# Four products in one split group, tiles written out, and a new order of remainders

**Trace summary.** How to read it: one execution, slowest core, us unless ns; L and a number is a source line. 1 busy time by engine, 2 the same in 40 slices (tenths; PEclk the granted TensorE clock), 3 DMA queues, 4 the chain that set the end, 5 groups by cost and what they waited for, 6 DMA issues and landing times.

```text
span 2237.2 us, 26822 instructions
## 1 busy us (share of the span) xinstructions
PE 2144.6 (96%) x8428; PEld 1437.1 (64%) x8428; DVE 1885.7 (84%) x1950; ACT 1587.1 (71%) x1816; POOL 1873.5 (84%) x1052
## 2 busy tenths in 40 slices
PE   0799999999999999999999999999999999999999
PEld 0466666666666666666666666666666666666665
DVE  1688889988888888988888888888889888898882
ACT  1677777777777777777777777776777777777663
POOL 7798888988898888988889888898888877777773
PEclk9899999999999999999999999999999999999999
DMA  3566776767666766667766677667766677666662
GB/s 78 140 151 164 168 160 147 159 162 175 151 145 150 179 160 151 147 159 168 164 144 150 162 166 171 138 151 169 177 142 152 150 167 172 141 152 140 146 140 57
DMA packets 113199, 339.40 MB, mean 152 GB/s; under 512 B 22641, under 2 KB 23409, under 8 KB 110130
## 3 DMA queue, kind: packets, MB, share of 16 engines
q0 software_dynamic: 47360, 226.53, 50.5%
q1 hardware_dynamic: 65714, 111.22, 15.5%
HBM read 11.56 MB, written 0.00 MB: 5 GB/s over the span
## 4 chain that ended last, share of the span: by engine, by line
PE 87%; DMA 8%; POOL 3%; issue 2%; ACT 1%; DVE 0%; POOLq 0%; SPq 0%
PE acc L416 18%; PE acc L424 18%; PE acc L417 18%; PE misc L407 17%; DMA minus<-sums 7%; PE ybank L402 5%; PE acc L482 4%; POOL emb L289 1%; PE misc L468 1%; PE misc L490 1%; PE misc L460 1%; PE ybank L382 1%; POOL low L313 1%; PE misc L382 0%; POOL emb L301 0%
## 5 line engine op out<-in xcount | busy, mean ns | idle before, releaser
L313 POOL TENSOR_TENSOR low<-raw,high 128x1024 fp32r<-128x1024 f32 (+1 forms) x512 | 1415.3, 2768 | 146.5 <-PE acc L424 108.4
L560 ACT CAST high<-raw 128x1024 fp32r<-128x1024 f32 (+1 forms) x512 | 565.2, 1151 | 311.1 <-DVE raw L644 305.4
L644 DVE TENSOR_TENSOR raw<-ybank,xr 128x1024 f32<-128x1024 f32 (+1 forms) x512 | 671.3, 1353 | 12.2 <-DMA xr<-xr 4.3
L416 PE MATMUL acc<-high,w2h 128*128 128x512 f32 x1152 | 516.5, 448 | 0.0
L644 DVE TENSOR_TENSOR sums<-ybank,xr 128x1536 f32<-128x1536 f32 x256 | 447.8, 1749 | 46.6 <-DMA minus<-sums 43.2
L407 PE MATMUL misc<-whole,w1t 128*128 128x512 f32 x1024 | 484.8, 596 | 0.0
L417 PE MATMUL acc<-high,w2l 128*128 128x512 f32 x1152 | 454.5, 395 | 0.0
L558 ACT ACTIVATE minus<-sums 128x1536 fp32r<-128x1536 f32 x256 | 381.5, 1490 | 3.6 <-PE acc L424 0.5
L648 DVE TENSOR_TENSOR whole<-ybank,bsb 128x512 f32<-128x512 f32 x512 | 328.8, 683 | 60.9 <-ACT bsb L578 56.8
L307 POOL DMA_DIRECT2D minus<-sums x256 | 282.1, 1102 | 113.0 <-PE acc L417 107.0
L424 PE MATMUL acc<-low,w2h 128*128 128x512 f32 x1152 | 355.4, 416 | 7.5 <-issue 7.5
(11 more groups left out here) (75 smaller groups left out, 1858.4 us busy)
## 6 DMA issues: line engine op xcount, KB each, us to landing
minus<-sums POOLq DMA_DIRECT2D x256, 768.0 KB, 6.8
xr<-xr SPq DMA_DIRECT2D x128, 224.0 KB
xr<-xr SPq DMA_DIRECT2D x128, 192.0 KB
xr<-xr SPq DMA_DIRECT2D x128, 160.0 KB, 2.5
emb<-neg POOLq DMA_DIRECT2D x16, 1024.0 KB, 6.7
xr<-xr SPq DMA_DIRECT2D x128, 96.0 KB, 2.4
xr<-xr SPq DMA_DIRECT2D x128, 64.0 KB
emb<-land SPq DMA_DIRECT2D x7, 1024.0 KB, 4.4
```

What stands on the lines that cost most here:

```text
L313: nc.gpsimd.tensor_tensor(rest_of(k), product_of(k), round_of(k).bitcast(F32), ALU.subtract)\
L416: nc.tensor.matmul(psum, weights[:, w, :], round_of(k)[:, i, :], start=first and i == 0, stop=False)
L560: nc.scalar.copy(round_of(k), product_of(k)).then_inc(s_round[k], 1)
L644: nc.vector.tensor_tensor(product_of(k), y, x, ALU.mult).then_inc(s_product[k], 1)
```

**Timings so far.**

- time, median of 3 runs: 2239.61 us (2239.58 to 2240.22)
- profiled execution: its own time, its span: 2239.01 us, 2237.2 us
- TensorE matmul busy: 2144.6 us (96%)
- VectorE busy: 1885.7 us (84%)
- GpSimd busy: 1873.5 us (84%)
- ScalarE busy: 1587.1 us (71%)
- DMA queue that the adding DMAs and gathers use: 226.53 MB, 50.5% of 16 engines
- granted TensorE clock, mean: 0.996 of full speed

**Computes.**

```python
def _cin_layer(h, h0, W, b):
    Wr = W.reshape(W.shape[0], Hn, Mn)
    x = jnp.einsum('bhd,bmd,ohm->bod', h, h0, Wr) + b[None, :, None]
    return jax.nn.relu(x)
x1 = _cin_layer(h0, h0, W1, b1)             # h0: (1024, 32, 64), 128 outputs
next_hidden, direct1 = x1[:, :64], x1[:, 64:]
direct2 = _cin_layer(next_hidden, h0, W2, b2)
z = jnp.sum(jnp.concatenate([direct1, direct2], axis=1), axis=-1)
h = jnp.concatenate([z, dense_ctx], axis=1)
h = jnp.maximum(h @ W_top1 + b_top1, 0.0)
h = jnp.maximum(h @ W_top2 + b_top2, 0.0)
y = h @ W_top3
```

**Patch.**

1. Group A holds all four y tiles times the unrotated copy, 2048 columns instead of 1536. The plain fp32 matmul, its buffer, its product on VectorE and its weights go; the adding DMA of A moves 1024 KB.
2. Every loop over tiles (`Fori`) is written out, on all engines.
3. GpSimd: the order of a chunk becomes A's DMA, gathers, Z, X, B, E's DMA, Y. The number of gathers per chunk is spread otherwise. The second adding DMA of the first tile moves into chunk 0.
4. TensorE and ScalarE take the groups in another order. For odd chunks the weights of A are taken in turned order, since y tile 0 then lies in the last bank.

```diff
-GROUP_YX = (((1, 2, 3), (0,)), ((1, 2, 3), (1,)), ((1,), (2, 3)), ((2,), (2, 3)), ((3,), (2, 3)), ((0,), (1, 2, 3)))
+GROUP_YX = (((0, 1, 2, 3), (0,)), ((1, 2, 3), (1,)), ((1,), (2, 3)), ((2,), (2, 3)), ((3,), (2, 3)), ((0,), (1, 2, 3)))
-SHARES = (2, 2, 3, 2, 2, 2, 2, 0, 3, 1, 3, 1, 3, 2, 2, 2)
+SHARES = (2, 2, 2, 2, 2, 2, 2, 2, 2, 1, 2, 1, 3, 2, 3, 2)
...
-            with pool.Fori(1, TILES - 2) as t:
+            for t in range(1, TILES - 2):
...
                 rest_by_dma(c, A)
-                rest_by_pool(c, B)
-                rest_by_pool(c, X)
-                if now and (g < MOVE_AT or later):
+                if now and g != MOVE_AT and (g < MOVE_AT or later):
                     for f in range(before, before + SHARES[g]):
                         gather(f)
-                rest_by_pool(c, Y)
-                rest_by_dma(c, E)
                 rest_by_pool(c, Z)
                 if now and g == ADD1_AT:
                     add_negative(neg1, s_add1)
-                if now and g == ADD2_AT:
+                if now and g == ADD2_AT or c == 0:
                     add_negative(neg2, s_add2)
+                rest_by_pool(c, X)
+                rest_by_pool(c, B)
+                rest_by_dma(c, E)
+                rest_by_pool(c, Y)
...
# TensorE
             if live(c - 2):
-                use_rest(c - 2, Z, last=True)
+                use_rest(c - 2, B)
             if live(c - 1):
-                use_round(c - 1, X)
+                use_round(c - 1, Z)
...
+            if live(c - 2):
+                use_rest(c - 2, Y, last=True)
             if live(c - 1):
-                use_round(c - 1, Y)
                 use_rest(c - 1, A)
...
                 use_round(c - 1, E)
                 use_round(c - 1, B)
+                use_round(c - 1, X)
             if live(c):
                 use_round(c, A, first=True)
             if live(c - 1):
-                pe.wait_ge(s_whole, c)
-                nc.tensor.matmul(before, w2w[:, :], whole[:, YS, :], start=False, stop=False).then_inc(s_wused, 1)
-                use_round(c - 1, Z)
-                use_rest(c - 1, Y)
-                use_rest(c - 1, B)
+                use_round(c - 1, Y)
+                use_rest(c - 1, Z)
+                use_rest(c - 1, X)
...
-            if live(c - 1):
-                use_rest(c - 1, X)
...
# ScalarE
             if live(c):
                 round_part(c, B)
+                round_part(c, X)
...
                 round_part(c, Z)
                 round_part(c, Y)
-                round_part(c, X)
...
# VectorE
-                nc.vector.tensor_tensor(whole[:, YS, :], ytile(0, 1 - parity), xr[:, 1 - parity, 0, :], ALU.mult).then_inc(s_whole, 1)
+                y = ybank[:, at:at + YS, :] if k == A else ...
```

More of the change, by code:

```diff
@@ L132, in dlrm_tower @@
         w2n = sb("w2n", [P, DMA_TILES, CIN], F32R)
-        w2w = sb("w2w", [P, CIN])
         bias2 = sb("bias2", [P, 1])
@@ L139, in dlrm_tower @@
         xr = sb("xr", [P, 2, XS, N])
-        whole = sb("whole", [P, YS + 1, N])
+        whole = sb("whole", [P, YS, N])
         sums = sb("sums", [P, DMA_TILES, N])
@@ L219, in dlrm_tower @@
         s_used = [sem(f"s_used{k}") for k in range(GROUPS)]
-        s_whole = sem("s_whole")
-        s_wused = sem("s_wused")
         s_x = sem("s_x")
@@ L244, in _ @@
             w2_of = W2.rearrange("p (t o) -> p t o", o=CIN)
-            sp.dma_start(w2s[:, :, :], w2_of[:, 0:SPLITS, :]).then_inc(s_w, 16)
-            sp.dma_start(w2w[:, :], w2_of[:, SPLITS, :]).then_inc(s_w, 16)
+            sp.dma_start(w2s[:, :, :], w2_of).then_inc(s_w, 16)
             sp.dma_start(bias2[:, :], b2).then_inc(s_w, 16)
@@ L274, in _ @@
                     move(1)
-            with sp.Fori(1, TILES - 1) as t:
+            for t in range(1, TILES - 1):
                 for g in range(PER_TILE):
@@ L319, in iteration @@
                 rest_by_dma(c, A)
-                rest_by_pool(c, B)
-                if now and later and g == MOVE_AT:
-                    pool.wait_ge(s_emb, (t + 1) * 16)
-                rest_by_pool(c, X)
-                if now and (g < MOVE_AT or later):
+                if now and g != MOVE_AT and (g < MOVE_AT or later):
                     before = sum(SHARES[MOVE_AT:g]) if g >= MOVE_AT else FIRST_SHARE + sum(SHARES[:g])
@@ L333, in iteration @@
                     pool.wait_ge(s_neg2, (t + 2) * 2)
+                if c == 0:
+                    pool.wait_ge(s_neg2, 2)
+                if now and later and g == MOVE_AT:
+                    pool.wait_ge(s_emb, (t + 1) * 16)
                 rest_by_pool(c, Z)
@@ L336, in iteration @@
                     add_negative(neg1, s_add1)
-                if now and g == ADD2_AT:
+                if now and g == ADD2_AT or c == 0:
                     add_negative(neg2, s_add2)
+                if now and later and g == MOVE_AT:
+                    before = sum(SHARES[MOVE_AT:g]) if g >= MOVE_AT else FIRST_SHARE + sum(SHARES[:g])
+                    for f in range(before, before + SHARES[g]):
+                        gather(f)
+                rest_by_pool(c, X)
+                rest_by_pool(c, B)
+                rest_by_dma(c, E)
+                rest_by_pool(c, Y)
             pool.wait_ge(s_idx, 16)
@@ L349, in _ @@
             add_negative(neg1, s_add1)
[L350 to L354, removed]
+            for f in range(8, FIRST_SHARE):
                 gather(f)
@@ L362, in _ @@
                 iteration(CHUNKS - 2 * PER_TILE + g, g, TILES - 2, later=False)
-            with pool.Fori(CHUNKS - PER_TILE, CHUNKS) as c:
+            for c in range(CHUNKS - PER_TILE, CHUNKS):
                 iteration(c, None, None, now=False)
@@ L408, in use_l1, with weight @@
                   .then_inc(s_l1sum, 1)
+            def weight(of, k, i):
+                return W_AT[k] + ((i + 1) % YS if k == A and of % 2 else i)
             def use_round(of, k, first=False):
@@ L414, in use_round @@
                 for i in range(GROUP_SIZE[k]):
-                    w = W_AT[k] + i
+                    w = weight(of, k, i)
                     nc.tensor.matmul(psum, weights[:, w, :], round_of(k)[:, i, :], start=first and i == 0, stop=False)
@@ L420, in use_rest @@
             def use_rest(of, k, last=False):
-                psum = here if last else before
+                psum = here if of == c - 2 else before
                 pe.wait_ge(s_rest[k], (of + 1) * (16 if k in BY_DMA else 1))
                 for i in range(GROUP_SIZE[k]):
-                    done = nc.tensor.matmul(psum, w2h[:, W_AT[k] + i, :], rest_of(k)[:, i, :],
+                    done = nc.tensor.matmul(psum, w2h[:, weight(of, k, i), :], rest_of(k)[:, i, :],
                                             start=False, stop=last and i == GROUP_SIZE[k] - 1)
@@ L441, in dense_step @@
                 elif n == 1:
-                    pe.wait_ge(s_whole, CHUNKS - 1)
+                    pe.wait_ge(s_product[E], CHUNKS - 1)
                 elif n < MLP_BANKS:
@@ L470, in pe_iteration @@
                 if live(c - 1):
-                    pe.wait_ge(s_whole, c)
+                    pe.wait_ge(s_product[E], c)
                 make_y(1, 0)
@@ L511, in _ @@
             pe.wait_ge(s_const, 32)
-            pe.wait_ge(s_w, 16 * 5)
+            pe.wait_ge(s_w, 16 * 4)
             pe.wait_ge(s_w1, 1)
@@ L517, in _ @@
                 pe_iteration(pe, c, c, 0)
-            with pe.Fori(1, TILES - 1) as t:
+            for t in range(1, TILES - 1):
                 for g in range(PER_TILE):
@@ L572, in act_iteration @@
             if live(c - 2):
-                act.wait_ge(s_used[Z], c - 1)
+                act.wait_ge(s_used[Y], c - 1)
                 sum2 = acc2[:, parity, :]
@@ L589, in act_iteration @@
                     copy_parts(act, 0, ((0, 1),) if c == 0 else ((1, 1), (2, 1)))
+                    if c == 0:
+                        for half in range(2):
+                            negate(act, neg2, 0, s_neg2, s_add1, half)
                 copy_parts(act, t, PARTS_AT[g])
@@ L605, in act_iteration @@
                     negate(act, neg1, 0, s_neg1, s_emb, half)
-                for half in range(2):
-                    negate(act, neg2, 0, s_neg2, s_add1, half)
             if isinstance(c, int) and c in (CHUNKS - 1, CHUNKS):
@@ L625, in _ @@
                 act_iteration(act, c, c, 0)
-            with act.Fori(1, TILES - 1) as t:
+            for t in range(1, TILES - 1):
                 for g in range(PER_TILE):
@@ L641, in product @@
                     dve.wait_ge(s_rest[k], of * (16 if k in BY_DMA else 1))
-                y = ybank[:, 1:YS, :] if len(ys) > 1 else again(ytile(ys[0], at), len(xs))
+                y = ybank[:, at:at + YS, :] if k == A else ybank[:, 1:YS, :] if len(ys) > 1 else again(ytile(ys[0], at), len(xs))
                 x = xr[:, at, xs[0]:xs[-1] + 1, :] if len(xs) > 1 else again(xr[:, at, xs[0], :], len(ys))
@@ L661, in dve_iteration @@
```

(10 more changed lines are left out.)

**Predicted.** The prediction took TensorE, busy for 96% of the span, to bound the kernel: 2239.6 - 20.5 (split product) - 7.5 (loop returns) = 2211.6 us, with 5 us added for longer waits; forecast 2216 us, range 2200 to 2238.

**After the run.** The edit hardly moved the run time (-0.27%).

The kernel after took 2234.02 us in the median of 7 runs (2229.95 to 2236.53), the kernel before 2239.61 us beside it (2236.22 to 2245.02). The ratio is 0.9973, 95% interval 0.996 to 0.9986: 5.6 us faster, a quarter of what was forecast. The profiled execution has a span of 2232.1 us, at a mean granted clock of 0.997.

What follows compares the result with a forecast made beforehand.

Steps and rivals of the forecast that it cites:

- TensorE bounds the kernel: Whole kernel: TensorE is busy for 96% of the span and hardly waits in its steady part.
- three split matmuls are 0.16 us shorter than the plain fp32 one: TensorE, each of 128 chunks: three split matmuls take 0.70 us against 0.86 for the plain one, 20.5 us saved in all.
- 7.5 us for the loop's returns: TensorE, returns of the loop over tiles: five stalls of up to 1.7 us go when written out, 7.5 us saved.
- VectorE gains: VectorE's products: a fourth tile costs at most 583 ns, and the product taken out cost 692.
- ScalarE has room: ScalarE: busy for 71%, so it has room.
- 5 us added for longer waits: Chunks with a 1024 KB transfer of the next rows beside group A's adding DMA wait longer: 5 us added.
- the 8.2 estimated: Group A's adding DMA: a third more data makes it land some 8.2 us after issue, against 6.8 before.
- Most chunks pass: Group A's buffer: its circle takes about 15 us of a 16.2 us chunk, so most chunks do not wait.
- The strongest case against: Group A's DMA lands after 9.6 us or more, TensorE waits 0.4 us every chunk: 2258 us; chance of slower 0.13.

**Why the prediction was wrong.**

The main cause of the measured outcome: the gain of the split product was lost again, and what is left, 5.6 us, is no more than the loops over tiles give when they are written out. That alone made the old kernel 8.2 us faster (2229.97 against 2238.20 us in the same session). The split product did take 0.161 us off TensorE's undisturbed chunk, 20.4 us in all, but its 1024 KB adding DMA needs the new orders: on top of the written-out loops the kernel took 2267.19 us with the split product in the old orders, 2246.45 with the plain product in the new ones, and 2234.02 with both. The new orders gave the 20 us back, 6.6 us by a longer undisturbed chunk and the rest by stalls, and perhaps 2 to 4 us more, which is not clear of the noise.

- **That TensorE bounds the kernel, and three split matmuls are 0.16 us shorter than the plain fp32 one, 20.5 us in all: right about the product, too much for the kernel.** With the split product and the old orders the undisturbed chunk (one without any stall) fell from 16.380 to 16.219 us. The new orders put 0.052 us back (16.271), so that of 20.5 us only 13.8 were left. That the new orders have a price without any wait was not in the sum.
- **7.5 us for the loop's returns: right.** Written out alone the old kernel gained 8.2 us, and its loss in the first chunks of tiles fell by 8.6. What was not seen is that the part does not stand alone: the kernel after, with its loops put back, took 2293.04 us, 59 us more.
- **That VectorE gains and ScalarE has room: the durations were right.** The product of four tiles takes 2292 ns, where 1749 + 583 = 2332 was the most expected, and ScalarE's busy share rose from 71 to 74%. VectorE still became what TensorE waits for (10.7 and 4.3 us in all), through the inputs that reach it late.
- **5 us added for longer waits: the step that failed.** Losses outside the loop's returns went from about 26 us to about 43.6, so this term was some 18 us. The prediction looked at the length of group A's transfer, and at what a 1024 KB transfer of the next rows beside it would do. That was the right mechanism for the old orders and the wrong one for the new: the transfer landed after 7.4 us, less than the 8.2 estimated, and with it cut back to 768 KB (one tile's remainder left out) the new kernel still took 2231.22 us, only 2.8 us less. What the prediction said nothing of are the transfers that the new orders let meet: the 1024 KB of the next rows are issued 1.2 us ahead of the first of the six rotations. The slowest rotation landed after 7.4 us, against 4.2 in the old orders written out, and VectorE's waits for rotations rose from 1.0 us to 22.1. Issuing the rows' transfers at the end of their chunk, in the new orders with the plain product, took 8.6 us off. In the new kernel itself the same move takes VectorE's waits for rotations away too, but group A's transfer then lands behind the rows' one and the kernel takes 2277.09 us.
- **"Most chunks pass" the circle of group A's buffer, 15 of 16.2 us: right for TensorE, not for VectorE.** TensorE waited for that DMA 5 times, for 2.3 us in all, but VectorE 101 times, for 120.2 us. With the transfer cut to 768 KB these 120.2 us fell to 8.1, and the time hardly changed.
- **The rest of the new loss** is in good part chunk 10 of each tile (of 16, counted from 0), 8.3 us, where a remainder of GpSimd comes late behind two gathers. With the gathers moved to the end of the chunk it fell to 3.1 us, and chunk 11 rose by 31.
- **The strongest case against, a larger DMA that lands so late that it holds TensorE, 2258 us,** named the right mechanism for a kernel without the new orders. There the remainder of A held TensorE for 40.2 us, beside the transfers of the next rows but not in every chunk, and the kernel ended at 2267.19 us, 9 above the forecast of that case; in the new kernel that wait is 2.3 us.
- **What a stall costs beyond its wait was in neither case.** In the worst chunk of the new kernel TensorE waited 3.7 us for VectorE and the chunk lost 7.05, since the granted clock then stood at 0.52 of full speed for 7 us. This happened once there, but for 48 us in all with the split product in the old orders, against 3 us with the plain product in the same orders, which is up to 22 us of that kernel's loss.

The sum of the misses: 6.7 us for the orders on TensorE, 12.8 us by which the losses exceeded the 5 us set for them, less 1.1 us that the loops gave beyond theirs, make 18.4 us, and 18.0 lie between 2216 and 2234. One reading was a little high: by its bytes (50.5% of the span for 226.53 MB) the queue's share is 3.9 us for a transfer of 768 KB, not 4.1, which moves the estimated landing from 8.2 to 8.1 us.

The Trainium skill, "DMA: Bandwidth & Descriptors", section "Queues, rings and completion order", says that every DMA engine takes turns between the queue rows that have work, packet by packet, so that transfers of different queues share it. The traces are in line with it: the rotations, on SyncE's queue, land after 2.5 us in the median, and the slowest, in a chunk where GpSimd's queue held the rows' DMA and both adding DMAs, after 7.4.

**What to carry to other kernels.**

Where one engine is busy for 96% and the DMA engines for 66% (74% in the kernel after), price a change in two sums: the engine's own chunk, and, for each large transfer, which others are in flight at the moment of its issue; a shorter chunk also leaves less time for each landing. Test parts one at a time and together: here the part that looked like housekeeping, the loops written out, was worth 8.2 us alone, the product with its orders nothing on top of it, and the same loops in the new orders 59 us. A stall can cost more than its wait, here up to twice as much, where the granted clock falls behind it. Read a change of order as a cost until the trace shows otherwise, and look at it chunk by chunk: TensorE's busy time lies between 2139 and 2166 us in all of these kernels, while their times lie between 2230 and 2293.

**What the runs showed of the hardware.**

- **The return of a loop has a price that depends on what surrounds it:** a wait of 1.5 us for TensorE in the kernel before, 5.2 us in the new orders (25.8 us in five). The Trainium skill, "Runtime: NRT & Kernel Launch", section "Instruction fetch mechanics", says that a taken branch outside the window of fetched code waits for a DMA that brings it. The rows fit: the stalls vanish when the loops are written out. That the return is dearer because its fetch meets more traffic is argued only; no run isolates it.
- **Behind a stall TensorE's clock can fall to its lower level.** At a loop's return in the new orders (the kernel after with its loops put back) TensorE idled 5.4 us up to 609.8, and from 608 to 612 us the granted clock was 0.50, 1.2 of 2.4 GHz; in the worst chunk of the kernel after it idled 3.2 us and then 0.5, up to 1343, and the clock was 0.52 from 1342 to 1349 us and 1.00 again from 1350. The returns of the kernel before, with waits of up to 1.7 us, left it at 1.00.
- **A transfer of 32 to 224 KB that takes 2.5 us in the median can take three times that.** In chunk 13 of the fifth tile, the worst of the kernel after (7.05 us lost), the transfers landed like this:

```profile
emb<-neg POOLq DMA_DIRECT2D x1, 1024.0 KB, 6.7
minus<-sums POOLq DMA_DIRECT2D x1, 1024.0 KB, 8.3
minus<-sums POOLq DMA_DIRECT2D x1, 768.0 KB, 7.5
xr<-xr SPq DMA_DIRECT2D x1, 224.0 KB, 5.8
...
xr<-xr SPq DMA_DIRECT2D x1, 96.0 KB, 7.4
```

- **The order of matmuls has a small price without any wait that the profile shows:** 16.219 us against 16.271 for a chunk with the same 49 fp32r matmuls, four plain ones, the five that spread the stack and the transposes. With the plain product the new orders cost half as much, 16.406 against 16.380 us. Where in the chunk it lies was not found.
- **An adding DMA of a third more bytes lands after a quarter more time:** 7.4 us against 5.9 in the median of the kernel after; with group A's cut to 768 KB both groups' land after 5.9.
